# Softmax tiles turned by VectorE blocks and transfers of block rows instead of TensorE, in a two-layer transformer block

### Which function is being tuned?

```python
x = L0_attn_hidden_states                      # (1, 2048, 256)
xn = _layernorm(x)
x = x + _L0_attn_ref(xn, ...) + _L0_ffn_ref(xn, ...)
xn = _layernorm(x)
x = x + _L1_attn_ref(xn, ...) + _L1_ffn_ref(xn, ...)   # attention and mixture of experts
...
def _L1_attn_ref(x, Wq, bq, Wk, bk, Wv, bv, Wo, bo):   # 16 heads of 128
    q = (x @ Wq + bq).reshape(b, h, t, dh)
    k = (x @ Wk + bk).reshape(b, t, h, dh).transpose(0, 2, 3, 1)
    v = (x @ Wv + bv).reshape(b, t, h, dh).transpose(0, 2, 1, 3)
    logits = jnp.einsum('bhtd,bhds->bhts', q, k) * scale
    mask = jnp.triu(jnp.full((t, t), -jnp.inf, dtype=x.dtype), k=1)
    weights = jax.nn.softmax(logits + mask, axis=-1)
    out = jnp.einsum('bhts,bhsd->bhtd', weights, v)
    return out.transpose(0, 2, 1, 3).reshape(b, t, h * dh) @ Wo + bo
```

### What was edited?

VectorE transposes the 32x32 blocks within the softmax tiles of a step (`turn`, two halves, into `tt`). Then 16 transfers of 32 partitions by 512 columns (64 KB each) move the block rows into `estg` (`landed`), 12 issued by SyncE and 4 by ScalarE. ScalarE copies the high part from there, and GpSimd, no longer VectorE, subtracts for the low part, in four groups of each step. The turned tiles have two sets of buffers (`pt`), `pr` and `tt` one each (before, `pr` had two), and `estg` is one landing buffer. Scores run two steps ahead of the values and go round three pairs of PSUM banks. Eight heads of the value product, not three, stand before the last step's values. The loads of the later weights are issued after the last step's low parts, where five of them were issued ahead before.

```diff
--- before.py
+++ after.py
@@ -1220,14 +1220,18 @@
...
+    RG = P // ZB
+    PR = 3
+    CST = 6
+    G0_STEPS = HJ + 2
...
-    CT, Y = 5, 6
-    CHOICE, TABLE = 1, 12
+    CHOICE, TABLE = 1, 11
+    LG, CT, Y = 7, 6 + STEP_SECS[TABLE - 1][0][0] % 2, 6
...
@@ -1239,11 +1243,14 @@
...
-        pth, ptl = [w[:, 0:NT * P].rearrange("p (t x) -> p t x", t=NT) for w in (wh, wl)]
...
+        QW = W0_COLS // 4
+        PT_AT = (0, 3 * QW)
+        pt = [[w[:, a:a + NT * P] for a in PT_AT] for w in (wh, wl)]
+        pr, tt = [qp[:, k, :] for k in range(2)]
...
+        pt_in = [sem(f"t_pt_in{g}") for g in range(RG)]
...
@@ -1326,15 +1340,23 @@
...
-        def flat(a, b):
-            return ps[:, 0:TC, :].rearrange("p a b -> p (a b)")[:, a:b]
+        def flat(i, a, b):
+            q = a // PAIR
+            bank = (2 * i + q) % PR * 2
+            return ps[:, bank:bank + 2, :].rearrange("p a b -> p (a b)")[:, a - q * PAIR:b - q * PAIR]
...
-        def turned(c):
-            return 4 + c % 2
+        def pt_rows(x, i, g):
+            return pt[x][i % 2].rearrange("p (t g r) -> p g t r", g=RG, r=ZB)[:, g]
+
+        def landed(g):
+            return estg[:, 0:2, :].rearrange("p s c -> p (s c)")[:, g * CH:(g + 1) * CH]
+
+        def landed_tiles(g):
+            return landed(g).rearrange("p (t r) -> p t r", r=ZB)
...
@@ -1367,15 +1386,38 @@
...
-                for k in range(STAGED + EARLY):
+                def turned_in(i):
+
+                    sp.wait_ge(tt_rdy, 2 * i + 2)
+                    if i:
+
+                        sp.wait_ge(pt_lo, RG * i)
+                    for g in range(RG - 1):
+                        for j in range(RG):
+                            sp.dma_start(landed(g)[j * ZB:(j + 1) * ZB], tt[g * ZB:(g + 1) * ZB, j * CH:(j + 1) * CH]).then_inc(pt_in[g], 16)
+
+                weights_in(0)
+                for i in range(N):
+                    turned_in(i)
+                    if i == TABLE:
+                        sp.wait_ge(r_v, 18)
+                        weights_in(1)
+                    if i == TABLE + 2:
+                        sp.wait_ge(cT_rdy, 1)
+                        sp.dma_start(ctab, cT[0:E + 1, :]).then_inc(ct_out, 16)
+                sp.wait_ge(pt_lo, RG * N)
+                for k in range(EARLY, EARLY + STAGED):
                     weights_in(k)
-
-                sp.wait_ge(cT_rdy, 1)
-                sp.dma_start(ctab, cT[0:E + 1, :]).then_inc(ct_out, 16)
                 sp.wait_ge(ct_out, 16)
+                sp.wait_ge(w_lo, EARLY)
                 for u in range(CSLOTS):
                     combine_in(u)
-                for k in range(STAGED + EARLY, 2 * NW + 2 * STAGED):
+                for k in range(EARLY + STAGED, 2 * NW):
+                    weights_in(k)
+
+                for g in range(RG):
+                    sp.wait_ge(pt_in[g], 16 * RG * N)
+                for k in range(2 * NW, 2 * NW + 2 * STAGED):
                     weights_in(k)
                 for u in range(NI1):
                     if u + 2 * STAGED < NI1:
@@ -1390,9 +1432,10 @@
...
-                    if i:
-
-                        pe.wait_ge(ex_rdy, exps(i - 1, (c // 2 + 1) * PAIR))
+                    p = 2 * i + c // 2
+                    if c % 2 == 0 and p >= PR:
+
+                        pe.wait_ge(ex_rdy, exps((p - PR) // 2, ((p - PR) % 2 + 1) * PAIR))
...
@@ -1402,38 +1445,29 @@
...
-                def turn(i, c):
-                    pe.wait_ge(ex_rdy, exps(i, (c + 1) * CH))
-                    if (i, c) == (0, 1):
-                        pe.wait_ge(mx_set, 1)
-                    if (i, c) == (TABLE, 1):
-                        pe.wait_ge(cT_rdy, 1)
-                    if i * TC + c >= 2:
-                        pe.wait_ge(pt_lo, i * TC + c - 1)
-                    for k in range(TC):
-                        t = c * TC + k
-                        e = nc.tensor.transpose(ps[:, turned(c), k * P:(k + 1) * P], pr[i % 2][:, t * P:(t + 1) * P], ident[:])
-                    e.then_inc(pT_ps, 1)
-
-                def values(i, c):
-                    pe.wait_ge(pt_lo, i * TC + c + 1)
+                def values(i, half):
+                    if half == 0:
+                        pe.wait_ge(pt_hi, RG * (i + 1))
+                        pe.wait_ge(pt_lo, RG * (i + 1))
                     for u, j, g, at in STEP_SECS[i]:
-                        for t in range(max(at, c * TC), min(at + j + 1, (c + 1) * TC)):
+                        for t in range(max(at, half * 2 * TC), min(at + j + 1, (half + 1) * 2 * TC)):
+                            if t == at and u == 1:
+                                pe.wait_ge(mx_set, 1)
                             if t == at and u >= 2:
                                 pe.wait_ge(oT_lo, u - 1)
                             for k, (a, b) in enumerate(PARTS):
-                                e = nc.tensor.matmul(ps[:, 6 + u % 2, 0:D], pt[a][:, t, :], xn[b][:, t - at, :], start=t == at and k == 0,
+                                e = nc.tensor.matmul(ps[:, 6 + u % 2, 0:D], pt[a][i % 2][:, t * P:(t + 1) * P], xn[b][:, t - at, :], start=t == at and k == 0,
                                                      stop=t == at + j and k == 2)
                             if t == at + j:
                                 e.then_inc(pv_ps, 1)
@@ -1452,25 +1486,32 @@
...
-                    if h >= NH // 2:
+                    if h == 0:
+
+                        pe.wait_ge(ex_rdy, cumx[N])
+                        pe.wait_ge(oT_hi, last_sec[G0_STEPS - 1] + 1)
+                        pe.wait_ge(oT_lo, last_sec[G0_STEPS - 1] + 1)
+                    if h == NH // 2:
                         pe.wait_ge(oT_hi, count)
...
@@ -1535,35 +1576,33 @@
...
                 for c in range(1, TC):
                     scores(0, c)
+                logits()
+                for c in range(TC):
+                    scores(1, c)
                 for i in range(N):
-                    if i + 1 < N:
-                        scores(i + 1, 0)
-                        scores(i + 1, 1)
-                    if i == 0:
-                        logits()
+                    if i + 2 < N:
+                        scores(i + 2, 0)
+                        scores(i + 2, 1)
+                    if i:
+                        values(i - 1, 1)
+                    if i + 2 < N:
+                        scores(i + 2, 2)
                     if i == TABLE:
                         combine_turn()
-                    turn(i, 0)
-                    turn(i, 1)
                     if i:
                         for u, _, _, _ in STEP_SECS[i - 1]:
                             turn_out(u)
-                    if i + 1 < N:
-                        scores(i + 1, 2)
-                    turn(i, 2)
-                    turn(i, 3)
-                    if i + 1 < N:
-                        scores(i + 1, 3)
-                    else:
-
-                        for h in range(3):
+                    if i + 2 < N:
+                        scores(i + 2, 3)
+                    if i == N - 1:
+
+                        for h in range(NH // 2):
                             head(h)
-                    for c in range(TC):
-                        values(i, c)
-                head(3)
+                    values(i, 0)
+                values(N - 1, 1)
                 for u, _, _, _ in STEP_SECS[N - 1]:
                     turn_out(u)
-                for h in range(4, NH):
+                for h in range(NH // 2, NH):
                     head(h)
                 for h in range(NH):
                     output_weights(h)
@@ -1580,18 +1619,28 @@
...
+                    if i:
+
+                        act.wait_ge(tt_rdy, 2 * i - 1 + a // PAIR)
+                    nc.scalar.activation(pr[:, a:b], flat(i, a, b), ACT.Exp, bias=nb[:, i % 2, k:k + 1], scale=SCALE,
+                                         accum_out=rs[:, i, x:x + 1]).then_inc(ex_rdy, 1)
+
+                def turned_in(i):
+
+                    act.wait_ge(tt_rdy, 2 * i + 2)
+                    if i:
+
+                        act.wait_ge(pt_lo, RG * i)
+                    g = RG - 1
+                    for j in range(RG):
+                        nc.scalar.dma_start(landed(g)[j * ZB:(j + 1) * ZB], tt[g * ZB:(g + 1) * ZB, j * CH:(j + 1) * CH]).then_inc(pt_in[g], 16)
+
+                def hi(i, g):
+                    act.wait_ge(pt_in[g], 16 * RG * (i + 1))
                     if i >= 2:
...
-                        act.wait_ge(pT_ps, (i - 1) * TC)
-                    nc.scalar.activation(pr[i % 2][:, a:b], flat(a, b), ACT.Exp, bias=nb[:, i % 2, k:k + 1], scale=SCALE,
-                                         accum_out=rs[:, i, x:x + 1]).then_inc(ex_rdy, 1)
-
-                def hi(i, c):
-                    act.wait_ge(pT_ps, i * TC + c + 1)
-                    if i:
-                        act.wait_ge(pv_ps, last_sec[i - 1] + 1)
```

(214 more changed lines are left out.)

4 lines of the change are left out of this document (1 added, 3 removed).

### What did one profiled run look like?

How to read it: one execution, slowest core, us unless ns; L and a number is a source line. 1 busy time by engine, 2 the same in 40 slices (tenths; PEclk the granted TensorE clock), 3 DMA queues, 4 the chain that set the end, 5 groups by cost and what they waited for, 6 DMA issues and landing times.

```text
span 654.9 us, 9693 instructions; the slowest of 8 cores (640.7 to 654.9 us)
## 1 busy us (share of the span) xinstructions
PE 582.4 (89%) x3702; PEld 526.8 (80%) x3702; DVE 409.5 (63%) x703; ACT 311.1 (47%) x570; POOL 187.1 (29%) x92
## 2 busy tenths in 40 slices
PE   4785999899899686867799999999999999998886
PEld 3664988789788565856699999998999998998786
DVE  3588579589867879486434555445543346338896
ACT  2673382463465232467434544434445436565552
POOL 1266146018026116274201100000000000496662
PEclk9886888788789797889979999999999999999998
DMA  8420000000000000310300100000001000266671
GB/s 194 151 65 17 1 1 0 1 2 0 2 0 1 1 1 1 120 46 2 95 24 20 46 2 1 1 2 0 3 1 34 1 1 2 86 199 178 172 196 58
DMA packets 15456, 28.20 MB, mean 43 GB/s; under 512 B 2465, under 2 KB 9266, under 8 KB 15410
## 3 DMA queue, kind: packets, MB, share of 16 engines
q1 hardware_dynamic: 15410, 27.58, 14.9%
HBM read 27.03 MB, written 0.28 MB: 42 GB/s over the span
## 4 chain that ended last, share of the span: by engine, by line
PE 40%; DMA 4%; DVE 3%; issue 2%; ACT 1%; SPq 0%; DVEq 0%; ACTq 0%
PE ps L1436 15%; PE ps L1405 14%; PE ps L1426 5%; DMA qp<-in_wexp 2%; DVE qp L1904 2%; PE ps L1481 2%; PE ps L1495 2%; DMA tie<-in_tie 1%; PE ps L1444 1%; PE ps L1517 1%; ACT w0h L1620 1%; DVE qp L1899 1%; DVE qkl L1841 0%; ACT qp L1630 0%; PE ps L1455 0%
## 5 line engine op out<-in xcount | busy, mean ns | idle before, releaser
L1719 DVE TENSOR_REDUCE mx<-ps 128x1 f32<-128x1024 f32 (+7 forms) x48 | 42.5, 910 | 105.9 <-PE ps L1405 100.3
L1712 POOL TENSOR_TENSOR w0l<-estg,w0h 128x768 fp32r<-128x768 f32 (+1 forms) x19 | 40.0, 2120 | 240.3 <-ACT w0h L1620 240.3
L1436 PE MATMUL ps<-w0h 128*128 128x256 f32 x272 | 78.2, 288 | 0.0
L1436 PE MATMUL ps<-w0h,w0l 128*128 128x256 f32 x272 | 76.9, 283 | 0.0
L1436 PE MATMUL ps<-w0l,w0h 128*128 128x256 f32 x272 | 76.9, 283 | 0.0
L302 PE MATMUL ps<-xh,w0h 128*128 128x512 f32 x128 | 56.0, 438 | 15.3 <-DVE hh L718 10.8
L1593 ACT ACTIVATE w0h<-ps 128x512 fp32r<-128x512 f32 x68 | 37.3, 596 | 64.6 <-PE ps L1426 64.5
L1405 PE MATMUL ps<-xTh,qkh 128*128 128x512 f32 (+2 forms) x158 | 62.1, 393 | 0.4 <-PEq L976 0.4
L1586 ACT ACTIVATE qp<-ps,nb 128x1024 f32<-128x1024 f32 (+7 forms) x48 | 41.1, 864 | 40.4 <-DVE nb L1729 33.5
L1405 PE MATMUL ps<-xTh,qkl 128*128 128x512 f32 (+2 forms) x158 | 58.1, 367 | 0.0
L1405 PE MATMUL ps<-xTl,qkh 128*128 128x512 f32 (+2 forms) x158 | 57.9, 366 | 0.0
(11 more groups left out here) (284 smaller groups left out, 1673.9 us busy)
## 6 DMA issues: line engine op xcount, KB each, us to landing
qp<-in_wexp SPq DMA_DIRECT2D x13, 384.0 KB, 4.8
estg<-in_wexp SPq DMA_DIRECT2D x12, 384.0 KB, 5.0
qp<-in_w SPq DMA_DIRECT2D x7, 512.0 KB, 3.5
qp<-in_wk SPq DMA_DIRECT2D x4, 512.0 KB, 7.1
estg<-in_wv SPq DMA_DIRECT2D x4, 512.0 KB, 9.0
estg<-in_wo SPq DMA_DIRECT2D x4, 512.0 KB, 3.6
acc<-in_x SPq DMA_DIRECT2D x3, 512.0 KB, 11.5
cst<-ctab SPq DMA_DIRECT2D x11, 128.0 KB, 4.0
```

The source lines that it names most:

```text
L1436: e = nc.tensor.matmul(ps[:, 6 + u % 2, 0:D], pt[a][:, t, :], xn[b][:, t - at, :], start=t == at and k == 0, stop=t == at + j and k == 2)
L1712: nc.gpsimd.tensor_tensor(b, staged(k), a.bitcast(F32), ALU.subtract).then_inc(w_lo, 1)
L1719: nc.vector.tensor_reduce(mx[:, i % 2, x:x + 1], flat(a, b), AX.X, ALU.max).then_inc(mx_rdy, 1)
```

### How fast was the old version?

| what | value |
|---|---|
| time, median of 2 runs | 670.46 us (663.13 to 677.78) |
| the profiled execution | 656.71 us, span of its slowest core 654.9 us |
| spans of the 8 cores | 640.7 to 654.9 us |
| TensorE busy | 582.4 us (89%) |
| VectorE busy | 409.5 us (63%) |
| ScalarE busy | 311.1 us (47%) |
| GpSimd busy | 187.1 us (29%) |
| mean granted TensorE clock, dies 0 and 1 | 0.955 and 0.919 |

### What did the forecast say?

The loop through one landing buffer, 12.8 us a step, was to replace TensorE's 14.0 as the bound: 17 steps at 1.2 us save 20, less 4 and 2, 14 net, from 670 to about 656 us. Expected 655 us, between 630 and 688.

### What happened to the run time?

Run time went up by 6.2%.

| | before | changed |
|---|---|---|
| time, median | 661.54 us (654.36 to 677.78, 10 runs) | 714.59 us (696.42 to 732.76, 12 runs) |
| profiled execution, slowest core | 656.71 us | 700.59 us |
| TensorE busy | 582.4 us (89%) | 575.1 us (82%) |
| GpSimd busy | 187.1 us (29%) | 272.0 us (39%) |
| cores | 640.7 to 654.9 us | 681.2 to 698.7 us |

The ratio to before is 1.062, 95% interval 1.053 to 1.071: slower. Most executions of the changed kernel had one die at a lower clock, which lifts its median; the ratio is taken without them. From here on single cores are compared on core 0, whose clock up to the attention is nearly the same in both traces (0.92 and 0.91).

A forecast was written before the change was run, and what follows sets the result against it.

The forecast's parts named there:

- TensorE bounds the steps: Attention steps: TensorE always busy; 272 transposes, 35 us in all, leave its path, so 14.0 us a step becomes 11.9.
- The loop through the landing buffer: Each step: transfers, landings, ScalarE copy and GpSimd subtractions through one buffer take about 12.8 us, between TensorE's 11.9 and 14.0.
- VectorE and ScalarE are no limit by their busy time: Attention steps: VectorE busy 19.76 of 40 us, ScalarE 18.42 of 40 plus 2.3 us of issues a step; neither limits.
- The first step's way through the loop is not covered: Start of the attention: the first pass through the landing buffer is exposed and costs about 4 us, an estimate.
- The late weights: Behind the last step: weights that now load there cost 2 us, an estimate.
- The slower way: Steps: loop's issues, landings and ScalarE's order reach 15 us or more, TensorE waits, clock falls, 690 us; slower by over 2%: 0.27.

### Why was the prediction wrong?

The forecast was 655 us from 670 us before, a ratio of 0.98. Measured were 714.59 us in the median and 696.42 us in the shortest execution, and a ratio of 1.062 (1.053 to 1.071): it said faster and it was slower.

**The main cause is the order of two engines' programs, VectorE's and ScalarE's.** In each step TensorE multiplies the turned softmax tiles with the tokens (`values`), turns the finished results, and needs their low parts back (`out_lo`, VectorE) before the next `values`. ScalarE prepares the results for the turning (`out_normed`). With both instructions moved ahead of what they stood behind, and nothing else changed, the kernel took 661.86 us, 1.016 of before: 4.6 of the 6.2 points are these two orders.

**The first gate is VectorE's.** `out_lo` stands behind the maxima of the last scores, and those wait for the very scores that TensorE computes just ahead of its next `values`. On core 0 the 14 step waits sum to 28.4 us, 2.0 to 2.1 us in 13 of them, and there was none before. The 16 transposes of a step took 1.7 us (256 of them 27.1 us, from the first start of each run to the start of what follows), so the wait alone gives back more than the change takes away. Taking 12 of the 16 transfers of each step away left these waits as they were and the time at 1.043 of before.

**Behind it stood a second gate on the same chain.** With `out_lo` moved ahead of the maxima alone the kernel took 683.88 us, 1.050 of before. TensorE then waited 27.5 us for ScalarE's `out_normed`, which stands behind GpSimd's last low part and four issues of transfers that take 2.69 us. With that moved ahead of the issues too it took the 661.86 us. Moving `out_normed` alone gave 689 to 690 us in its two shorter executions, 1.051 to 1.053 of before. Each gate hides the other: neither alone is worth more than about 1.2 points.

**With the waits went a lower clock.** TensorE had a granted clock of 1.00 in all its steps before and 0.92 over the steps of the changed kernel. After 6 of the 14 waits of about 2 us the next 24 matmuls took 4.3 to 4.6 us and not 3.1, near half the full 2.4 GHz, about 1.4 us more each. That is 8.4 us. About half of the low clock lies elsewhere, around four longer waits of 3.0 to 4.1 us at both ends of the steps: 0.75 over the first 20.7 us and 0.53 from 568.2 to 579.0 us. With both orders mended the waits in the middle steps were 0.3 to 1.2 us, no such slow group followed them, and the clock was 1.00 from 400 to 480 us.

**The balance of the steps on core 0:** 256 of the transposes lie there, -27.1 us; 30 matmuls of the third step's scores moved ahead of the first `values`, -5.9 us; waits 42.9 instead of 0.6, +42.3 us. That is +9.3 us, and +28.5 us were measured. The other 19.2 us fit the clock: 0.92 of 263.6 us is a loss of about 21 us, an estimate. With both orders mended the same sum is -27.1 and -5.9 us, 20 us more of waits and about 7 us for a clock of 0.97: -6 us, and -4.2 us were measured.

**Point by point:**

- *TensorE bounds the steps, 35 us of transposes come off its path, 11.9 us a step are left.* The work was oversized: the 1.04 us of 8 transposes held the end of the last one, which overlaps what follows. By their starts 8 took 0.79 to 0.88 us, so 272 are some 29 us and 12.3 us a step are left. And the sum took the busy time that is left for its time. A step took mostly 14.0 to 17.2 us, since TensorE idled in every one.
- *The loop through the landing buffer (issues, landings, copies on ScalarE, subtractions on GpSimd, then the next step's issues) takes 12.8 us a step and is the limit.* Its prices held: an issue 0.59 us (0.57 forecast), landing 2.0 us (1.8), the copy 0.63 us (0.55), the subtraction 1.29 us (1.27). It was not the limit of the kernel as changed: only 3 of the 68 copies waited for a landing, and with all 16 transfers in a row from SyncE the kernel took no longer. With both orders mended 25 copies waited for a landing, and the rounds of the loop took 12.3 to 13.8 us from 365 to 455 us, 12.8 on average, as forecast. There TensorE's steps took mostly 12.4 to 13.1 us. TensorE's own 12.3 us lie just under that. The trace points to the loop as the limit of those steps, by way of ScalarE's four issues, behind which the high part of the results still stands; no run showed it alone.
- *VectorE and ScalarE are no limit by their busy time.* This is the step that failed. Both are idle for more than half of the stretch, and both hold TensorE, by what stands ahead of one short instruction in their program: waits of 42.9 us, where the forecast had none. The sum of an in-order engine says nothing about when its instruction runs. I had priced the issues as ScalarE's busy time and not as a gate.
- *The first step's way through the loop is not covered, 4 us.* TensorE waited 4.05 us for the first low parts, as forecast. The start as a whole grew by 8.8 us on core 0 (29.8 us from the first scores to the first values, not 21.0), since 5.9 us of the third step's scores moved into it out of the steps, and 16 transposes left it. The kernels with other orders and transfers have that start too (28.8 to 29.3 us).
- *The late weights cost 2 us.* The part behind the heads grew by 4.0 us in the changed kernel and by 0.9 us in the one with both orders mended; no run took the weights alone. Not seen was the drain of the pipeline: even with both orders mended TensorE waited 6.6 us ahead of the values of the last step but one.
- *The slower way: waits in each step, a falling clock, 690 us.* The outcome came near it (696 and 700 us in the two shortest executions), but that is in part luck, as the waits were others. I had blamed the loop and ScalarE's exponentials. In the trace of the changed kernel the loop has slack, and the maxima of VectorE were the gate. Only with `out_lo` moved did the loop's last low part and ScalarE's issues hold TensorE.

The Trainium skill, page "DMA: Bandwidth & Descriptors", section "Rules for kernel authors", says that spreading DMAs over issuing engines adds no bandwidth and only saves issue time. Here even the saved issue time bought nothing: with all 16 transfers from SyncE the kernel took 1.061 of before against 1.062. No run here measures the bandwidth.

With both orders mended the kernel is still 1.6% behind the one before. On core 0 the steps with their heads take 4.2 us less than before (230.9 us, not 235.1), and the start takes 8.3 us more. Since 5.9 us of scores moved from the one to the other, the steps gain nothing on equal work: what the middle ones save, the waits at the end take back.

### What carries over to other kernels?

When work leaves the bounding engine, list for each of its remaining waits the instruction that releases it, and read what stands ahead of that instruction in its own engine's program. If anything there waits for the bounding engine's latest output, the two run in turns, however idle the helper is. A transfer issued from a compute engine is such a thing too: its wait and its issue hold everything behind it. Gates on one chain hide each other, so a mend that gains little alone may be one of two. Once the gates are gone, look for the next limit: here the trace points to the loop through the one buffer.

### What was not expected of the hardware?

- A wait of 2.0 to 2.1 us of TensorE was followed by about 3 us at near half speed in 6 of 14 cases on one core and by full speed in the others, in steps of equal work. What decides was not found.
- Block transposes of 1024 float32 columns on VectorE took 1.25 us, as long as a maximum over 1024 columns (1.22 us).
- Taking away 12 of 16 transfers of 64 KB a step (DMA share 0.30 to 0.07 from 400 to 480 us) left a subtraction on GpSimd at 1.29 us (median 1286 ns, 1288 with all transfers) and gained under 2%: no contention of transfers with this subtraction showed.
